# Skipped fallback code as an inner loop in TensorE's program, one branch around each fallback, and a narrower last step in a dense score pass

### Which function is being tuned?

```python
h = relu(layernorm(x)); x = x + L0(h)   # three graph convolutions: D^-1/2 (A + I) D^-1/2 @ (h @ W) + b
h = relu(layernorm(x)); x = x + L1(h)   # attention over edges, as below
h = relu(layernorm(x)); x = x + L2(h)   # multi-head edge attention, two batch norms, an MLP
h = relu(layernorm(x)); x = x + L3(h)   # weighted sum over edges

def L1(h):
    h = h @ kernel
    logits = leaky_relu(concat([h[src], h[dst]]) @ kernel_attention, 0.2)
    scores = exp(clip(logits, -2, 2))
    denom = segment_sum(scores, src)
    return segment_sum(h[dst] * (scores / denom[src])[:, None], src)
```

### What was edited?

Three edits. First, two or three separate `If(R > 1)` blocks in a row become one block, on each engine that had them, in all four fallbacks. Second, in the fallback of layers 0 and 3, the 25 unrolled pieces of TensorE (eight matrix products each) become one piece and a loop of twelve turns with two pieces. None of this code runs for these inputs; only the branches around it do. Third, in layer 1's dense pass the steps of 13 blocks stop at column 3125 instead of 3200 (1589 columns instead of 1664) on ScalarE and VectorE, and a small memset fills the rest of the score buffers with zeros once.

```diff
             def pe_part(pe):
                 R = reg_general(pe)
-                with pe.If(R > 1), pe.Fori(0, R - 1) as r:
-                    with pe.Fori(0, NG) as g:
...
-                        for h in range(NB):
-                            pe.wait_ge(f_hh, n * NB + h + 1)
-                            pe.wait_ge(f_add, n * NB + max(h - 1, 0) + 1)
-                            if degrees and h == NB - 1:
-                                pe.wait_ge(f_dev, n + 2)
-                            for t in range(TILES):
-                                last = nc.tensor.matmul(ps[1 + h % 2][:, 0:W], LOH[:, t, :], OHH[:, h % 2, t, :],
-                                                        start=(t == 0), stop=(t == TILES - 1))
-                            last.then_inc(f_mm, 1)
-                with pe.If(R > 1):
+                with pe.If(R > 1):
+                    with pe.Fori(0, R - 1) as r:
+                        with pe.Fori(0, NG) as g:
...
+                            def piece(q, made, added):
+                                pe.wait_ge(f_hh, made)
+                                pe.wait_ge(f_add, added)
+                                for t in range(TILES):
+                                    last = nc.tensor.matmul(ps[1 + q][:, 0:W], LOH[:, t, :], OHH[:, q, t, :],
+                                                            start=(t == 0), stop=(t == TILES - 1))
+                                last.then_inc(f_mm, 1)
+
+                            if degrees:
+                                pe.wait_ge(f_dev, n + 2)
+                            piece(0, n * NB + 1, n * NB + 1)
+                            with pe.Fori(0, NB // 2) as i:
+                                piece(1, n * NB + i * 2 + 2, n * NB + i * 2 + 1)
+                                piece(0, n * NB + i * 2 + 3, n * NB + i * 2 + 2)
                     if degrees:
                         pe.wait_ge(g_again, 1)
                         fr_rows(pe)
                     pe.wait_ge(over, 1)
...
             def s_dve(dve):
                 R = reg_general(dve)
                 with dve.If(R > 1):
                     round_reset(dve, l1_reset)
...
-                with dve.If(R > 1), dve.Fori(0, R - 1) as r:
-                    round_setup(dve, [upd, opened], r)
...
-                with dve.If(R > 1):
+                    with dve.Fori(0, R - 1) as r:
+                        round_setup(dve, [upd, opened], r)
...
                     V.tensor_copy(relc[:, 0:1, :], rel[:, 0:1, :]).then_inc(s_over, 1)
...
+                def width(i):
+                    b, b0_, n = steps[i]
+                    return min(n * P, N - b0_ * P) if n == 13 else n * P
...
-                            q, m = i % 2, n * P
+                            q, m = i % 2, width(i)
...
+                        V.memset(SM[:, :, N - 12 * P:13 * P], 0.0).then_inc(d_zero, 1)
...
-                        pe.wait_ge(d_zero, 1)
+                        pe.wait_ge(d_zero, 2)
```

More of the change, by code:

```diff
@@ L898, in sp_part @@
                                 sp.dma_start(o, i).then_inc(g_wld, 16)
[L899 to L913, removed]
+                    with sp.Fori(0, R - 1) as r:
+                        with sp.Fori(0, NG) as g:
+                            n = r * NG + g
+                            sp.wait_ge(opened, r + 1)
+                            sp.sem_inc(g_go, 1)
+                            b = sp.value_load(basei[0:1, bass.ds(g, 1)], min_val=0, max_val=LAST)
+                            sp.wait_ge(g_free, n + 1)
+                            sp.sem_inc(g_go, 1)
+                            sp.dma_start(ST[:, :, :], dense[:, :, bass.ds(b, W)]).then_inc(g_ld, 16)
+                            sp.wait_ge(f_add, n * NB + NB + 1)
+                            sp.sem_inc(g_go, 1)
+                            sp.dma_start(dense[:, :, bass.ds(b, W)], ST[:, :, :]).then_inc(g_st, 16)
+                            sp.wait_ge(g_st, n * 16 + 16)
+                            sp.sem_inc(g_free, 1)
                     if degrees:
@@ L979, in dve_part, with add @@
-                with dve.If(R > 1):
+                    with dve.Fori(0, R - 1) as r:
+                        round_setup(dve, [upd, opened], r)
+                        with dve.Fori(0, NG) as g:
+                            n = r * NG + g
+                            tiles = lambda a: a.rearrange("p g t -> p (g t)")
+                            at = bass.ds(g, 1)
+                            shape = [P, TILES, W]
+                            V.tensor_tensor(OHD[:], iota64[:, None, :].to_broadcast(shape),
+                                            tiles(relc[:, at, :])[:, :, None].to_broadcast(shape), ALU.is_equal).then_inc(f_eq, 1)
+                            dve.wait_ge(f_eq, n + 1)
+                            V.tensor_tensor(OHW[:], OHD[:], tiles(GW[:, at, :])[:, :, None].to_broadcast(shape), ALU.mult).then_inc(f_oh, 1)
+                            V.tensor_tensor(LOH[:], iota400[:, None, 0:P].to_broadcast([P, TILES, P]),
+                                            tiles(GP[:, 0, at, :])[:, :, None].to_broadcast([P, TILES, P]), ALU.is_equal).then_inc(f_oh, 1)
+                            dve.wait_ge(f_oh, n * 2 + 2)
+                            if degrees:
+                                b = dve.value_load(basei[0:1, at], min_val=0, max_val=LAST)
+                                dve.wait_ge(f_dmm, n + 1)
+                                dve.wait_ge(f_dev, n + 1)
+                                V.tensor_tensor(DINV[:, bass.ds(b, W)], DINV[:, bass.ds(b, W)], ps[0][:, 0:W], ALU.add).then_inc(f_dev, 1)
+                            def add(h):
+                                dve.wait_ge(f_mm, n * NB + h + 1)
+                                if h == 0:
+                                    dve.wait_ge(g_ld, n * 16 + 16)
+                                V.tensor_tensor(ST[:, h, :], ST[:, h, :], ps[1 + h % 2][:, 0:W], ALU.add).then_inc(f_add, 1)
+                            for h in range(NB):
+                                V.tensor_scalar(M8[:, h % 2, :], tiles(GP[:, 1, at, :]), float(h), None, ALU.is_equal).then_inc(f_m8, 1)
+                                dve.wait_ge(f_m8, n * NB + h + 1)
+                                if h >= 2:
+                                    dve.wait_ge(f_mm, n * NB + h - 1)
+                                V.tensor_tensor(OHH[:, h % 2, :, :], OHW[:], M8[:, h % 2, :, None].to_broadcast(shape), ALU.mult).then_inc(f_hh, 1)
+                                if h:
+                                    add(h - 1)
+                            add(NB - 1)
@@ L1007, in pe_part @@
-                with pe.If(R > 1):
+                with pe.If(R > 1):
+                    with pe.Fori(0, R - 1) as r:
+                        with pe.Fori(0, NG) as g:
+                            n = r * NG + g
+                            pe.wait_ge(f_oh, n * 2 + 2)
+                            if degrees:
+                                pe.wait_ge(f_dev, n + 1)
+                                for t in range(TILES):
+                                    last = nc.tensor.matmul(ps[0][:, 0:W], ones[:], OHW[:, t, :], start=(t == 0), stop=(t == TILES - 1))
+                                last.then_inc(f_dmm, 1)
+                            def piece(q, made, added):
+                                pe.wait_ge(f_hh, made)
+                                pe.wait_ge(f_add, added)
+                                for t in range(TILES):
+                                    last = nc.tensor.matmul(ps[1 + q][:, 0:W], LOH[:, t, :], OHH[:, q, t, :],
+                                                            start=(t == 0), stop=(t == TILES - 1))
+                                last.then_inc(f_mm, 1)
+                            if degrees:
+                                pe.wait_ge(f_dev, n + 2)
+                            piece(0, n * NB + 1, n * NB + 1)
+                            with pe.Fori(0, NB // 2) as i:
+                                piece(1, n * NB + i * 2 + 2, n * NB + i * 2 + 1)
+                                piece(0, n * NB + i * 2 + 3, n * NB + i * 2 + 2)
@@ new lines, in s_act, with stage, body @@
+                    with act.Fori(0, R - 1) as r:
+                        with act.Fori(0, G_PAIRS) as i:
+                            n = r * G_PAIRS + i
+                            act.wait_ge(opened, r + 1)
+                            def stage(s):
+                                act.wait_ge(s_gp[s], n + 1)
+                                g = bass.ds(4 * i + 2 * s, 2)
+                                nc.scalar.copy(st_src[:, s, :].rearrange("p (g t) -> p g t", g=2), srcF[:, g, :]).then_inc(s_st[s], 1)
+                                nc.scalar.copy(st_rel[:, s, :].rearrange("p (g t) -> p g t", g=2), relc[:, g, :]).then_inc(s_rel[s], 1)
+                                act.wait_ge(s_win[s], 32 * n + 32)
```

(178 more changed lines are left out.)

293 lines of the change are left out of this document (47 added, 246 removed).

### Where does the old version spend its time?

The page is one execution under the profiler, slowest core; times in us unless marked ns, Lnnn a source line. Parts: engine busy times, 40 slices in busy tenths (PEclk is TensorE's granted clock), DMA queues, the critical chain, the costliest instruction groups (busy, mean ns, idle before and its releaser), DMA issues. The chain is left out here.

```text
span 2448.8 us, 36792 instructions
## 1 busy us (share of the span) xinstructions
PE 2073.5 (85%) x12595; PEld 1676.3 (68%) x12596; DVE 1617.6 (66%) x3601; ACT 1193.3 (49%) x3129; POOL 774.5 (32%) x848
## 2 busy tenths in 40 slices
PE   5999999979999998887877778777777777767799
PEld 4999999944646447887766767676767676754445
DVE  4999999900000004998688989898989898973200
ACT  4999999900000004886455555454545454543300
POOL 3000000000000000000377777777777777750000
PEclk7999999989999998999899999999999998987799
DMA  4345455588787973753445454545454545440586
GB/s 104 108 148 152 126 162 157 154 296 278 269 301 226 337 247 74 131 113 63 126 139 165 140 164 140 165 139 166 138 166 139 166 138 165 140 131 28 178 302 202
DMA packets 450148, 409.17 MB, mean 167 GB/s; under 512 B 185866, under 2 KB 359796, under 8 KB 449946
## 3 DMA queue, kind: packets, MB, share of 16 engines
q1 hardware_dynamic: 406132, 298.75, 40.3%
q0 software_dynamic: 38656, 106.27, 14.8%
q10 hardware_dynamic: 5158, 1.61, 0.3%
HBM read 275.48 MB, written 110.58 MB: 158 GB/s over the span
## 5 line engine op out<-in xcount | busy, mean ns | idle before, releaser
L1637 POOL DMA_INDIRECT l_kv_rows<-rows_kv,src_i x784 | 746.5, 952 | 264.8 <-issue 216.4
L1838 PE MATMUL psum<-w_onehot,w_lo_weighted 128*128 128x225 f32 (+4 forms) x1960 | 368.2, 338 | 28.0 <-DVE w_onehot L1732 27.9
L1838 PEld LDWEIGHTS psum<-w_onehot,w_lo_weighted 128*128 128x128 f32 x1960 | 343.3, 205 | 53.3 <-DVE w_onehot L1732 46.5
L745 PE MATMUL psum<-w_onehot,w_lo_weighted 128*128 128x225 f32 (+4 forms) x1960 | 340.5, 320 | 4.5 <-DVE w_onehot L718 4.5
L1732 DVE TENSOR_SCALAR w_onehot<-psum,blk_key 128x225 f32<-128x225 f32 (+4 forms) x980 | 341.8, 394 | 0.0
L1087 PE MATMUL psum<-l_dense_in,l_h_rows 128*128 128x512 f32 (+2 forms) x870 | 340.8, 538 | 0.0
L745 PEld LDWEIGHTS psum<-w_onehot,w_lo_weighted 128*128 128x128 f32 x1960 | 320.2, 191 | 8.0 <-DVE w_onehot L718 4.6
L1673 ACT ACTIVATE w_lo_weighted<-w_lo,blk_w 128x128 f32<-128x128 bf16 x980 | 308.6, 395 | 0.0
L1822 PE MATMUL psum<-l_messages_exps,l_onehot 128*64 128x136 f32 x1568 | 205.1, 284 | 116.3 <-DVE l_messages_exps L1789 116.2
L1131 DVE TENSOR_TENSOR l_layer_out<-psum,dinv_bcast 128x512 f32<-128x512 f32 (+2 forms) x21 | 13.1, 624 | 419.3 <-PE psum L1087 396.6
L765 ACT ACTIVATE w_lo_weighted<-w_lo,blk_w 128x128 f32<-128x128 bf16 x882 | 275.2, 406 | 20.9 <-DVE w_lo L711 19.6
(11 more groups left out here) (286 smaller groups left out, 2774.8 us busy)
## 6 DMA issues: line engine op xcount, KB each, us to landing
l_dense_in<-dense_w SPq DMA_DIRECT2D x87, 1280.0 KB, 6.5
dense_w<-w_columns SPq DMA_DIRECT2D x25, 1600.0 KB, 8.6
dense_w<-w_columns SPq DMA_DIRECT2D x12, 3200.0 KB, 12.8
counts<-w_count_columns SPq DMA_DIRECT2D x25, 800.0 KB, 5.2
l_dense_in<-dense_w SPq DMA_DIRECT2D x18, 960.0 KB, 5.0
l_dense_in_early<-dense_w SPq DMA_DIRECT2D x13, 1280.0 KB, 7.2
l_kv_rows<-rows_kv,src_i POOLq DMA_INDIRECT x784
l_dense_in<-dense_w SPq DMA_DIRECT2D x17, 452.5 KB, 3.7
```

Of the source, the lines that this page charges most:

```text
L745: last = nc.tensor.matmul(A_PS[p % 2][:, j % 2, a:a + n], LW[:, k, t, :], OH[:, k, o:o + n], start=(t == 0), stop=(t == TB - 1), skip_grou ...
L1637: pool.indirect_dma_start(out=KV[:, k, t, :], out_offset=None, in_=t_kv, in_offset=bass.IndirectOffsetOnAxis(ap=srcI[:, g, t:t + 1], axis= ...
L1838: last = nc.tensor.matmul(B_PS[j % 2][:, a:a + n], BLW[:, j % SL, t, :], BOH[:, j % SL, o:o + n], start=(t == 0), stop=(t == TB - 1), skip ...
```

### How fast was the old version?

| what | value |
| --- | --- |
| median of 3 runs (lowest, highest) | 2443.16 us (2437.85, 2443.53) |
| the profiled execution's own time | 2450.54 us |
| span of that execution | 2448.8 us |
| TensorE busy | 2073.5 us (85%) |
| VectorE busy | 1617.6 us (66%) |
| ScalarE busy | 1193.3 us (49%) |
| instruction queues q8 and q14 | 109 and 93 packets, 1.79 and 0.76 MB |

### Did it help?

The kernel needs nearly the same time, 0.42% less.

The kernel after the change took 2432.24 us (median of 5 runs, 2428.12 to 2433.09), against 2443.08 us before (median of 5). The ratio is 0.9958, with a 95% interval of 0.9943 to 0.9972: 6.8 to 13.9 us faster. The profiled execution took 2430.78 us and has a span of 2429.1 us.

A forecast was written before the change was run, and what follows sets the result against it. VectorE was taken to bound layer 1's dense pass, TensorE what follows the starts of layers 0 and 3. Gains of 3.6, 3, 2.5, 1.5 and 1 us made 11.6: 2443.2 - 11.6 = 2431.6, predicted 2432 us, range 2424 to 2441.

The forecast's parts named there:

- narrower steps in layer 1: Layer 1's dense pass, bound by VectorE: 48 instructions 78 ns shorter each, less about 0.1 us for the memset: 3.6 us.
- start of layer 0: TensorE, starting 8.0 us after the first load was issued, was to start sooner with fewer branches and shorter code: 3 us.
- start of layer 3: TensorE, through 4.1 us after ScalarE, was to start sooner with fewer branches and shorter code: 2.5 us.
- start behind layer 1's dense pass: VectorE's 4.64 us of idle time after layer 1 was to shrink with one branch in place of several: 1.5 us.
- start before the batch norms: The passing over unused code before the batch norms was to shrink with fewer branches: 1 us.
- somewhat under half: Share of the lateness at stage starts that one branch and a TensorE block about a fifth as long should take away.
- The rival of a slower kernel: One far jump per engine costs, joining blocks lengthens it; 4 us lost at two starts, about 2448 us; slower: chance 0.04.

### Why was the prediction right in sum and wrong in its parts?

The main cause of the 10.8 us between the medians (2443.08 and 2432.24 us) is that TensorE no longer waits for a fetch of instructions when it jumps over the unused code of layers 0 and 3: it starts 6.3 us sooner in layer 0 and 3.7 us sooner in layer 3. Eight traces were taken: of the kernel before, of the changed one twice, and of five variants. In each of the four in which TensorE was late, its first product came 1.45 to 1.82 us behind the landing of a 16 KB instruction packet, at both starts. In each of the four in which it was early, no such packet landed in the 12 us before that product. With the loop in TensorE's unused code alone and all branches as before, the starts were as early and the kernel was 2.4 to 6.8 us faster; with the branches alone joined the ratio was 1.0001 (0.9991 to 1.0010). The second cause is the narrower steps of layer 1's dense pass, 3.9 us.

The prediction of 2432 us met the measured 2432.24 us, and that closeness is luck: the starts of layers 0 and 3 were put 4.5 us too low, the other two starts 4.0 us too high, and nothing was put down for the clock.

| term | forecast us | by the two traces us |
| --- | --- | --- |
| narrower steps in layer 1 | 3.6 | 3.9 |
| start of layer 0 | 3 | 6.3 |
| start of layer 3 | 2.5 | 3.7 |
| start behind layer 1's dense pass | 1.5 | 0.3 |
| start before the batch norms | 1 | 1.8 longer |

- The narrower steps: right. 75 columns fewer made an instruction 75 ns shorter (78 forecast), VectorE bounds the pass before and after, and all of it reached the pass's end. With this edit alone the pass took 185.6 us instead of 189.3.
- That one branch and a shorter TensorE block take away "somewhat under half" of the lateness at the starts of layers 0 and 3 (8.0 and 4.1 us) is the step that failed. The forecast spread the lateness over the branches and the length of the code. It is nearly all one wait for instructions: 8.01 us fell to 1.71, and 4.06 to 0.31. With 13 pieces of skipped code instead of 25 the whole lateness was still there, with 3 the wait was gone, so the cost doesn't grow with the length. Two of its figures were also off in themselves: 2.5 of 4.1 us is more than half, and the block has an eighth of its matrix products left (24 of 200), not a fifth.
- The 1.5 us at VectorE's start behind layer 1's dense pass failed, because they counted branches. Going from three to one on VectorE saved 0.3 us there; the code that VectorE jumps over had kept its size.
- The 1 us before layer 2's batch norms failed in sign. TensorE arrived 0.6 us sooner at the 50 products that turn the sums, and then stood 3.66 us among them where it had stood 1.28. It waits for a 16 KB instruction packet there too: in all eight traces it goes on 1.4 to 1.7 us behind the landing of one. This packet starts to move within 0.01 us of the end of the last packet of the kernel's own transfers then running in queue q1, 8.8 to 9.0 us behind VectorE's last addition, so the wait ends at nearly the same point in every trace, 11.1 to 11.7 us behind that addition. What differs is how many products are done by then: 18 to 20 records in the three kernels with 25 unrolled pieces in layer 0's fallback, 6 to 9 in those with three pieces, and none in the kernel with 13. Apart from the joined branches the skipped code of this stage is the same in all of them; what differs is the length of TensorE's program ahead of it, and so the place where the jump lands. That the place decides how much can run before the wait fits all of these traces; no run moved the code and changed nothing else.
- The rival of a slower kernel, that one far jump costs and not the number of branches, had the mechanism right and its consequence wrong: the far jump is what costs, but joining blocks did not make any start later.

The terms by the traces add to 12.4 us, more than the measured 10.8. In the trace after, some of that was lost to TensorE's granted clock, a term that the forecast did not have. These are the first 10 us of TensorE's work in layer 0 in two stretches of 5 us, with the granted clock behind the busy times, first in the kernel before and then after:

```profile
503.59:508.59 5.00, 5.00 (x10) 2.54 (x11) 0.00 (x0) 0.00 (x0) 0.00 (x0) 0.61 1.05 390
508.59:513.59 5.00, 5.00 (x16) 2.54 (x15) 0.00 (x0) 0.00 (x0) 0.00 (x0) 1.00 1.05 387
```

```profile
491.07:496.07 5.00, 5.00 (x9) 2.69 (x10) 0.00 (x0) 0.00 (x0) 0.00 (x0) 0.50 1.01 349
496.07:501.07 5.00, 5.00 (x15) 2.33 (x14) 0.00 (x0) 0.00 (x0) 0.00 (x0) 0.90 1.05 395
```

TensorE starts at half its clock (1.2 GHz) in both, but the earlier one runs longer at it, and the first output chunk, from TensorE's first product to VectorE's first read of its sums, took 31.3 us instead of 30.2. The way from the end of layer 0's dense stage to the first step of layer 1's dense pass, with the same 173 records of products, took 34.3 us instead of 32.7, also at a lower clock:

```profile
932.84:965.51 32.67, 27.43 (x173) 23.71 (x174) 12.24 (x32) 12.19 (x28) 0.00 (x0) 0.90 0.03 8
921.37:955.72 34.35, 29.12 (x173) 24.46 (x174) 12.41 (x34) 12.16 (x28) 0.00 (x0) 0.85 0.04 9
```

Layer 2's batch norms took 0.9 us longer (52.1 against 51.2 us), for a reason that is not shown. Less these 1.0, 1.7 and 0.9 us, 8.8 of the 12.4 us are left, inside the interval of 6.8 to 13.9 us; measured a second time, the change was worth 8.8 us (2436.02 against 2444.81 us). The two losses to the clock do not belong to an early start as such: another execution of the same changed kernel took 29.9 and 32.7 us in these two places, and the kernel with 13 pieces, which starts late, 31.3 and 34.3 us.

### What carries over to other kernels?

Code that is branched over can cost time: here its price was a wait for the fetch behind the jump, 6.3 and 3.7 us, on the engine that bounds the next stage. Write such fallback code as loops, short enough that the jump over it needs no fetch (three pieces here, not thirteen), and don't expect much from merging branches that lead to the same places. When code ahead changes its length, look again at the jumps behind it: the wait can move there. It is found by an idle time with no releaser that ends at a fixed distance behind the landing of an instruction packet. Compare stretches of equal length: packets in a long stretch and none in a short one show nothing, and the 8 KB packets here came with and without the wait.

### What did the runs show of the hardware?

The cost of a jump over unused code is a step: 3 pieces of skipped code (24 matrix products) left TensorE 0.58 us behind ScalarE in layer 3, 13 pieces (104 products) 3.82 us and 25 pieces (200 products) 4.06 us. The first product came 1.75 to 1.82 us behind the landing of the 16 KB instruction packet with two branches around the code, and 1.45 to 1.50 us with one.

A fetch can stand behind the kernel's own transfers. Before the batch norms the 16 KB packet started as the last packet of queue q1 ended, within 0.01 us in all eight traces. At the start of layer 0, where q1 took 95.8% of the DMA engines' time and the loads of the dense matrix had just been issued, the packet started 5.1 to 5.4 us behind the first load in all eight; in layer 3, where the engines were nearly idle, it started about 1.0 us behind ScalarE's table load, and the same jump cost 3.7 us instead of 6.3. That the transfers are what made the fetch of layer 0 later fits this, and was not tested apart from the other differences of the two stages.

One branch less on TensorE was worth 0.3 to 0.6 us at these starts, two less on VectorE 0.3 to 0.5 us behind layer 1.
